# Causal mask of the score maxima: from mask products on TensorE to a fused add and maximum on VectorE

### Which function is being tuned?

```python
scores = jnp.einsum('bhqd,bhkd->bhqk', q, k) / jnp.sqrt(jnp.asarray(D, x.dtype))
causal = jnp.tril(jnp.ones((s, s), dtype=bool))
scores = jnp.where(causal, scores, -jnp.inf)
attn = jax.nn.softmax(scores, axis=-1)
out = jnp.einsum('bhqk,bhkd->bhqd', attn, v)
```

### What was edited?

The mask product of the diagonal items is gone. In its place VectorE runs one `tensor_tensor_reduce` a head on these items: it adds a 512-wide mask tile, aligned so that its last 128 columns meet the diagonal block, to the scores in PSUM, writes the sum to a bf16 tile that nothing reads, and accumulates the row maximum. Items off the diagonal keep the reduction of both heads. `mask_kq` and the mask products of the second pass are unchanged. There is one more wait, on VectorE's own semaphore, for the tile that the sum is written to.

```diff
-        mask_qk = sb("mask_qk", [P, P], BF16)
+        mask_qk = sb("mask_qk", [P, QB], BF16)
+        masked = sb("masked", [P, 2, 2, QB], BF16)
...
-                                       start=True, stop=not diagonal)
-                        if diagonal:
-                            mm = pe.matmul(ps[:, bank, width - P:width], identb[:, :],
-                                           mask_qk[:, :], start=False, stop=True)
+                                       start=True, stop=True)
...
-                    V.tensor_reduce(mx[:, half, t, 2 * pair:2 * pair + 2],
-                                    ps[:, bank:bank + 2, 0:width], AX.X, ALU.max)\
-                     .then_inc(m_used, 1)
+                    if half == b:
+                        if i >= 2:
+                            dve.wait_ge(m_used, at(m_used, img, i - 1))
+                        for a in range(2):
+
+                            h = 2 * pair + a
+                            ins = V.tensor_tensor_reduce(out=masked[:, i % 2, a, 0:width], in0=ps[:, bank + a, 0:width],
+                                                         in1=mask_qk[:, QB - width:QB], scale=1.0, scalar=MASKED,
+                                                         op0=ALU.add, op1=ALU.max,
+                                                         accum_out=mx[:, half, t, h:h + 1])
+                        ins.then_inc(m_used, 1)
+                    else:
+                        V.tensor_reduce(mx[:, half, t, 2 * pair:2 * pair + 2],
+                                        ps[:, bank:bank + 2, 0:width], AX.X, ALU.max)\
+                         .then_inc(m_used, 1)
...
-            step(V.tensor_scalar(mask_qk[:, :], kst[:, K_MQK:K_MQK + P], MASKED, None, ALU.mult))
+            step(V.memset(mask_qk[:, :], 0.0))
+            step(V.tensor_scalar(mask_qk[:, QB - P:QB], kst[:, K_MQK:K_MQK + P], MASKED, None, ALU.mult))
```

### What does the profiler show before the change?

The page is one execution under the profiler, slowest core; times in us unless marked ns, Lnnn a source line. Parts: engine busy times, 40 slices in busy tenths (PEclk is TensorE's granted clock), DMA queues, the critical chain, the costliest instruction groups (busy, mean ns, idle before and its releaser), DMA issues.

```text
span 1654.4 us, 32958 instructions
## 1 busy us (share of the span) xinstructions
PE 1591.4 (96%) x13294; PEld 1034.5 (63%) x13294; DVE 1185.8 (72%) x2537; ACT 904.4 (55%) x1329; POOL 173.6 (10%) x244
## 2 busy tenths in 40 slices
PE   5889999999999999999999999999999999999999
PEld 3534666556765666656766567665666556665676
DVE  6787777767686776957768678676777677686644
ACT  4126654566545655466554665446654566546665
POOL 2300111000300003001020010200121000300000
PEclk9999999999999999999999999999999999999999
DMA  4302001100201002010020100210011100200000
GB/s 157 90 1 65 2 22 48 49 1 1 60 10 49 1 1 68 1 49 1 1 68 2 49 1 1 68 38 12 2 40 29 49 2 1 68 1 11 1 11 11
DMA packets 25276, 47.32 MB, mean 29 GB/s; under 512 B 7410, under 2 KB 17138, under 8 KB 23844
## 3 DMA queue, kind: packets, MB, share of 16 engines
q1 hardware_dynamic: 15584, 27.75, 6.0%
q0 software_dynamic: 6048, 9.25, 2.4%
q10 hardware_dynamic: 3492, 8.21, 1.4%
HBM read 19.82 MB, written 6.29 MB: 16 GB/s over the span
## 4 chain that ended last, share of the span: by engine, by line
PE 66%; DVE 25%; issue 4%; ACT 3%; POOL 1%; DMA 1%; SPq 0%; DVEq 0%; ACTq 0%
PE ps L443 20%; PE ps L739 14%; PE ps L684 10%; DVE mx L1188 7%; PE ps L478 6%; DVE room L1375 4%; DVE acc L1359 3%; PE ps L624 3%; PE ps L531 2%; PE ps L518 1%; PE ps L450 1%; PE ps L651 1%; PE ps L482 1%; DVE u L1058 1%; PE ps L652 1%
## 5 line engine op out<-in xcount | busy, mean ns | idle before, releaser
L914 ACT ACTIVATE room<-ps,b_sb 128x512 f32<-128x512 f32 x384 | 263.1, 685 | 430.7 <-PE ps L443 430.7
L739 PE MATMUL ps<-wout_h,room 128*128 128x192 f16 x3072 | 458.7, 246 | 0.0
L1375 DVE SCALAR_TENSOR_TENSOR room<-room 128x512 f16<-128x512 f32 x384 | 262.9, 688 | 183.7 <-ACT room L922 181.4
L739 PE MATMUL ps<-wout_l,room 128*128 128x192 f16 x1536 | 377.5, 246 | 0.0
L739 PEld LDWEIGHTS ps<-wout_h,room 128*128 128x128 f16 x3072 | 285.8, 98 | 35.5 <-issue 3.2
L894 ACT ACTIVATE room<-ps 128x1024 f32<-128x1024 f32 (+3 forms) x288 | 224.8, 811 | 149.6 <-PE ps L482 112.2
L1188 DVE TENSOR_REDUCE mx<-ps 128x2 f32<-128x1024 f32 (+3 forms) x288 | 265.5, 952 | 35.4 <-PE ps L628 18.3
L922 ACT ACTIVATE room<-room 128x512 f16<-128x512 f32 x384 | 241.9, 630 | 33.9 <-PE ps L739 0.4
L684 PE MATMUL ps<-room,v 128*64 128x512 f32 (+3 forms) x1152 | 231.7, 486 | 1.0 <-DVE o L1320 1.0
L739 PEld LDWEIGHTS ps<-wout_l,room 128*128 128x128 f16 x1536 | 150.2, 98 | 27.1
L624 PE MATMUL ps<-qk 96*128 96x512 f16 (+3 forms) x576 | 151.9, 330 | 12.9 <-DVE mx L1188 9.6
(11 more groups left out here) (203 smaller groups left out, 2319.7 us busy)
## 6 DMA issues: line engine op xcount, KB each, us to landing
xc<-x_ch SPq DMA_DIRECT2D x8, 768.0 KB, 5.7
qk<-qk_all SPq DMA_DIRECT2D x96, 64.0 KB, 2.4
out<-acc ACTq DMA_DIRECT2D x16, 384.0 KB, 2.3
qk<-qk_all POOLq DMA_DIRECT2D x93, 64.0 KB, 2.5
xt<-x_tok SPq DMA_DIRECT2D x7, 768.0 KB, 7.0
qk<-qk_all POOLq DMA_DIRECT2D x96, 32.0 KB, 2.0
qk<-qk_all SPq DMA_DIRECT2D x93, 32.0 KB, 2.4
room<-w_in SPq DMA_DIRECT2D x2, 1024.0 KB, 13.6
```

The lines of the kernel that those rows point to most:

```text
L739: mm = pe.matmul(dst, hid[:, s, tok], w[:, n, :], start=(k == 0 and m == 0 and t % 2 == 0), stop=False, skip_group_check=True)
L914: act.activation(h32[:, i % N_H, :], ps[:, H_BANK[i], :], ACT.Gelu, scale=1 / (U_SCALE * W_SCALE), bias=b1_sb[:, n:n + 1])\
L1375: V.scalar_tensor_tensor(out=h_l[:, s, :], in0=h32[:, s, :], scalar=A_SCALE, in1=h_h[:, s, :], op0=ALU.mult, op1=ALU.subtract)\
```

### How fast was the old version?

| | before |
|---|---|
| median of 3 runs | 1657.01 us (1654.55 to 1657.74) |
| span of the profiled execution, beside the three timed runs | 1654.4 us, beside 1654.55, 1657.01 and 1657.74 us |
| TensorE busy | 1591.4 us, 96% |
| VectorE busy | 1185.8 us, 72% |
| ScalarE busy | 904.4 us, 55% |
| mask products of the maxima (line 628) | 384, 76.4 us busy, 220 ns each |
| reductions of the maxima (line 1188) | 288, 265.5 us busy, 952 ns each |
| chain that ended last | TensorE 66%, VectorE 25%, of it line 1188 7% |

### What was expected?

TensorE was taken to bound most of the span, VectorE the second half of the woven maxima. Terms of 15 + 2 - 10 = plus 7 us gave 1664 us, between 1645 and 1686 us in 8 of 10 cases.

### Did it help?

The edit hardly moved the run time (+0.35%).

The changed kernel takes 1662.60 us (median of 5 runs, 1661.01 to 1662.66); the kernel before took 1656.31 us beside it (1654.33 to 1657.74). The ratio is 1.0035, with a 95% interval of 1.0023 to 1.0048: slower by 0.35%, 6.3 us by the medians. The profiled execution took 1662.6 us, its span is 1660.7 us.

A forecast was written before the change was run, and what follows sets the result against it.

The forecast's parts named there:

- What a mask product is worth: TensorE, diagonal items: each of 384 dropped products moves the next by only 0.06 us, about 23 us in all.
- What the fused pair costs: VectorE, 192 diagonal reductions: two instructions take 1.38 us against 1.22 us, plus 0.16 us an item, 31 us in all.
- counter-case: VectorE instructions overlap by some 0.09 us, most of the 23 us returns, about 1640 us; faster by over 0.2%: chance 0.28.
- Which half pays: Queries' second half: VectorE sets the pace, costing 15 us; first half of seven later images: TensorE leads, 10 us return.
- The net of the later images: Seven later images: 13 us of second-half VectorE cost less 10 us of first-half TensorE savings, about plus 3 us.
- The first image: First image's maxima: longer VectorE work in both halves, 4 us, of which 2 us for 12 first-half items without cover.

### Why the time rose: right in direction and size, wrong in where

The forecast was 1664 us, plus 7 us, and 1662.6 us was measured, plus 6.3 us. The sum came out near by luck: it gave the seven later images plus 3 us and the first image plus 4 us, where the trace has plus 0.5 and plus 5.8 us, the latter for a reason that it did not name. An item below is one unit of the search for the maxima (128 queries, one half of the keys, two heads); a pair is the two fused instructions that replace the reduction of a diagonal item.

- **The main cause.** In the seven images whose maxima are woven into the expert stage, the two sides of the change cancel: with the mask products left out alone (the maxima are not masked then) these images took 6.9 us less, with the fused pairs added alone 7.0 us more, and with both 0.6 us more. Most of the loss that remains lies in the first image, whose maxima stand by themselves: there the change lengthens the stretches in which TensorE's clock is granted at half, 1.2 GHz. The profiled execution was 5.8 of its 6.3 us late by the end of the first image's second pass, the one for the exponentials. Putting TensorE products back in that image alone, as work that nothing reads, took the ratio from 1.0035 and 1.0031 in two measurements of the whole change to 1.0011 (1.0002 to 1.0021), and the mean granted clock from 0.9934 and 0.9938 to 0.9966 (1 is 2.4 GHz).
- **What a mask product is worth: right.** It was put at 0.06 us, not the 0.22 us of its duration. A diagonal item of 256 keys went from 0.34 to 0.22 us.
- **What the fused pair costs: wrong size.** It was put at 0.16 us an item over the reduction, 31 us of VectorE, from durations without overlap. From start to start a pair of 512 columns takes 1.22 us and the reduction 1.13 us, so 0.09 us; VectorE's busy time rose by 13.7 us, from 1185.8 to 1199.5. The overlap of some 0.09 us that the forecast named in its counter-case holds for the fused instruction too; a pair still costs more than the reduction. The Trainium skill says in "VectorE: DVE Perf Modes", under "Two Vector instructions with no wait between them", that an operation which also writes out its accumulator is two instructions, the main one and an accumulator read. The trace agrees, with 384 reads of 83 ns, of which 312 start together with the next instruction.
- **Which half pays: wrong.** The forecast was that TensorE leads in the first half of the queries, where all its savings come back (10 us in seven images), and VectorE in the second, where none do. With the mask products left out alone an image gained 0.60 us in the first half, where 12 items of 0.12 us had been saved, and 0.40 us in the second; with the fused pairs added alone it lost 0.24 and 0.64 us, and 0.18 us more until the last reduction. VectorE's reductions lag behind TensorE in parts of both halves: TensorE's waits for maxima grew from 19.3 to 41.1 us under the whole change, which is nearly all of the 23 us saved. Nor did VectorE lead throughout the second half before the change, as one stretch of 4 us without a gap had suggested: in the seven later images it stood idle for 26.3 us ahead of its reductions until TensorE's products were done, 16.9 us of it in the second halves. The net of the later images was forecast at about plus 3 us (13 us of the 15 us for second halves, less 10) and is 0.5 us.
- **The first image: a term missing.** It was given 4 us, as longer VectorE work in both of its halves. Its maxima took 0.6 us longer; the rest of the 5.8 us lies before and behind them, 2.7 and 2.5 us, where the granted clock of TensorE fell from 0.89 to 0.77 (30 to 45 us) and from 1.00 to 0.74 (112 to 125 us).
- **The counter-case, 1640 us: did not happen.** It had most of the 23 us come back, because a pair would cost hardly more than the reduction. Even with VectorE's work unchanged, dropping the later images' mask products gave 1649.75 us, ratio 0.9960, since VectorE's reductions as they were already held TensorE up.

The clock's share can be estimated. In every kernel with ten executions or more, the time rose by 0.8 to 1.2 us for each 0.001 of mean clock lost. In the second measurement the whole change had 0.9938 against 0.9975 beside it, so 3.0 to 4.4 us of the 5.2 us between the means are the clock's. At the same clock of 0.995 the changed kernel took 1660.16 us (two executions) and the kernel before 1658.55 us (five on that chip), 1.6 us less, of which the later images hold 0.6 us by their trace.

What stays open: the half-clock stretches differ between executions of one kernel (the kernel before ran from 1654.2 to 1658.9 us, with clocks of 0.999 to 0.995), and the part ahead of the maxima in the first trace is not shown to be the change's, as the setup alone (the wider mask tile and its memset) gave 1.0005 (0.9996 to 1.0014). The change in the first image alone gave 1.0014 (1.0005 to 1.0023) and in the later images alone 1.0010 (1.0001 to 1.0019). Both hold the setup; with it counted once they add up to 1.0019, the low end of the 1.0031 (1.0019 to 1.0044) of the whole. The interval of the kernel with the products put back, up to 1.0021, just meets that of the whole change, from 1.0019, and the two ran on different chips; on its own chip the change in the first image alone, without those products, had a clock of 0.9945. That missing products lower the clock rests on the means of the kernels without them (0.9934 to 0.9955) against 0.9962 to 0.9980 with them; why they lower it, and why both sides together lose more clock than either, was not found.

### What carries over to other kernels?

Price an instruction moved between engines by its step from start to start on both: here 0.06 us of a 0.22 us product against 0.09 us of a pair that looks 0.16 us longer. If the engine that receives the work is the one that the other already waits for, try each side alone: 23 us of saved products turned into 21.8 us of waits, and an engine with 72% busy time had little to give in that stage. Before a product is taken out of a thin stretch of TensorE, look at the granted clock there: filler of the same size kept the mean clock at 0.9966, against 0.9934 and 0.9938 without, and took the loss from 0.35 and 0.31% to 0.11%.

### What did the runs show of the hardware that was not expected?

- The two-operand add with a running maximum, from PSUM in 32 bits with a bf16 mask, steps 0.21, 0.48 and 0.61 us for 128, 384 and 512 columns, and its accumulator read of 83 ns adds no step. The 128-column step stands in the same timeline of VectorE after:

```profile
286.63 0.28 DVE L1192 CUSTOM_DVE_ANT_0 masked<-ps,mask_qk 128x128 bf16<-128x128 f32 x1
286.84 0.08 DVE L1192 DVE_READ_ACCUMULATOR2_ANT mx<- 128x1 f32 x1
286.84 0.28 DVE L1192 CUSTOM_DVE_ANT_0 masked<-ps,mask_qk 128x128 bf16<-128x128 f32 x1
```

- One and the same kernel spreads over 4.3 us with its mean granted clock: 1654.5 us at 0.999 and 1658.8 us at 0.995. A difference of some 0.2% between two kernels with a thin first stage can be that alone, so the clock of every execution has to stand beside its time.
- The cost of a lower clock can hide behind a saving. With the first image's mask products gone and VectorE's reductions as before, the mean clock fell to 0.9955 from 0.9971 and the ratio was 1.0001 (0.9992 to 1.0010). Yet that kernel took 1658.9 us at a clock of 0.994 and 1656.5 us at 0.996, where the kernel before took 1658.0 us at 0.996.
